# VectorE opens a tile's softmax sum with one add of two probability blocks, without a copy

### What is the reference?

```python
x = x + attn(layernorm(x))
x = x + ffn(layernorm(x))

def attn(inputs):                       # l = 2048, H = 16, D = 64
    q, k, v = split(inputs @ W_qkv)     # (b, l, H, D) each
    score = einsum('bihd,bjhd->bijh', q, k) / D ** 0.5
    masked_score = score * mask + 1e+30 * (mask - 1.0)
    wmat = softmax(masked_score, axis=2)
    return einsum('bijh,bjhd->bihd', wmat, v).reshape(b, l, H * D) @ W_out
```

### What was edited?

For every tile but the first (`first_dve < NB * t`: VectorE's share begins with a full unit) the copy of the first unit into `sum_dve` is left out. At the next unit one add takes both probability buffers and writes `sum_dve`. The count of `dve_added` goes up by one less per tile, and the first unit's buffer is released by that add. Tile 0, where VectorE begins with a diagonal unit, keeps its copy.

```diff
@@ attention: counts of dve_added @@
-            if dve_adds(n, s):
+            if dve_adds(n, s) and j == first_dve(n, t) < NB * t:
+                freed[n, s] = ("dve", dve_ops + 1)
+            elif dve_adds(n, s):
                 dve_before[n, s] = dve_ops
                 dve_ops += 1
                 freed[n, s] = ("dve", dve_ops)
@@ add_unit @@
+                    if j == first_dve(n, t) and d < 0:
+                        return
                     dve.wait_ge(exp_done, n * U + s + 1 + 2)
-                    if j == first_dve(n, t) and (t == 0 or d < 0):
+                    if j == first_dve(n, t) + 1 and first_dve(n, t) < NB * t:
+                        nc.vector.tensor_tensor(sum_dve[t % 2][:], probs[(s - 1) % PR][:], probs[s % PR][:],
+                                                ALU.add).then_inc(dve_added, 1)
+                        return
+                    if j == first_dve(n, t) and t == 0:
                         nc.vector.tensor_copy(sum_dve[t % 2][:], probs[s % PR][:]).then_inc(dve_added, 1)
                         return
```

### Where does the old version spend its time?

The page is one execution under the profiler, slowest core; times in us unless marked ns, Lnnn a source line. Parts: engine busy times, 40 slices in busy tenths (PEclk is TensorE's granted clock), DMA queues, the critical chain, the costliest instruction groups (busy, mean ns, idle before and its releaser), DMA issues. The chain is left out here.

```text
span 1899.6 us, 34290 instructions
## 1 busy us (share of the span) xinstructions
PE 1829.7 (96%) x13464; PEld 1123.3 (59%) x13464; DVE 1281.1 (67%) x2123; ACT 806.0 (42%) x982; POOL 978.3 (51%) x532
## 2 busy tenths in 40 slices
PE   7999998999999999999999999999999999998998
PEld 5877776555555555555555555555555555555897
DVE  5365652868676767776777768686767676747565
ACT  3222113454545454545454454545454545454221
POOL 1011001667665858575665656666758585746211
PEclk9999999999999999999999999999999999999999
DMA  5646445212121212212121312121212121023551
GB/s 208 224 179 232 167 156 210 68 36 78 47 67 47 73 46 68 62 58 68 46 74 45 82 49 79 35 79 45 69 47 73 47 68 52 24 74 106 178 190 56
DMA packets 150782, 171.33 MB, mean 90 GB/s; under 512 B 44618, under 2 KB 91744, under 8 KB 150624
## 3 DMA queue, kind: packets, MB, share of 16 engines
q1 hardware_dynamic: 150624, 169.15, 28.2%
HBM read 97.02 MB, written 71.57 MB: 89 GB/s over the span
## 5 line engine op out<-in xcount | busy, mean ns | idle before, releaser
L1017 DVE TENSOR_REDUCE f_part_max<-b_ring 128x1 f32<-128x512 f32 (+3 forms) x1200 | 674.6, 603 | 300.5 <-PE b_ring L850 205.4
L948 ACT ACTIVATE b_probs<-b_scores 128x1024 f32<-128x1024 f32 (+3 forms) x640 | 566.9, 898 | 614.2 <-PE b_scores L822 347.8
L1123 POOL TENSOR_TENSOR b_sum_pool<-b_sum_pool,b_probs 128x1024 f32<-128x1024 f32 x237 | 569.7, 2404 | 32.1 <-POOL b_sum_pool L1123 0.5
L1123 POOL TENSOR_TENSOR b_sum_pool<-b_probs 128x1024 f32<-128x1024 f32 x48 | 115.1, 2397 | 320.5 <-ACT b_probs L948 197.4
L822 PE MATMUL b_scores<-f_split 64*128 64x512 f32 (+2 forms) x1920 | 267.8, 381 | 10.5 <-ACT b_probs L948 8.7
L822 PE MATMUL b_scores<-b_split 64*128 64x512 f32 (+2 forms) x1920 | 267.7, 381 | 2.9 <-ACT b_probs L948 2.7
L886 PE MATMUL b_o_acc<-b_probs,f_v_in 128*64 128x512 f32 (+3 forms) x1280 | 270.2, 543 | 0.0
L886 PE MATMUL b_o_acc<-b_probs,b_v_in 128*64 128x512 f32 (+3 forms) x1280 | 269.0, 541 | 0.6 <-ACT b_probs L948 0.6
L1049 DVE TENSOR_TENSOR g_sum_dve<-g_sum_dve,b_probs 128x768 f32<-128x768 f32 (+3 forms) x243 | 233.8, 962 | 34.4 <-ACT b_probs L948 26.4
L822 PEld LDWEIGHTS b_scores<-b_split 64*128 64x128 f32 x1920 | 164.7, 185 | 51.3 <-issue 21.2
L822 PEld LDWEIGHTS b_scores<-f_split 64*128 64x128 f32 x1920 | 166.6, 186 | 47.4 <-issue 18.9
(11 more groups left out here) (135 smaller groups left out, 2293.2 us busy)
## 6 DMA issues: line engine op xcount, KB each, us to landing
f_raw<-k_t SPq DMA_DIRECT2D x32, 512.0 KB, 4.8
f_raw<-q_t SPq DMA_DIRECT2D x32, 512.0 KB, 5.8
g_recip<-r_t SPq DMA_DIRECT2D x128, 128.0 KB, 3.0
o_t<-g_o_norm SPq DMA_DIRECT2D x64, 256.0 KB, 2.0
q_t<-a_stage_a SPq DMA_DIRECT2D x32, 256.0 KB, 2.4
q_t<-a_stage_d SPq DMA_DIRECT2D x32, 256.0 KB, 2.0
k_t<-a_stage_a SPq DMA_DIRECT2D x32, 256.0 KB, 2.0
k_t<-a_stage_d SPq DMA_DIRECT2D x32, 256.0 KB, 2.0
```

Source lines behind the costliest of these rows:

```text
L948: nc.scalar.activation(probs[s % PR][:, :, off:], scores[s % 2][:, :, off:], ACT.Exp, scale=scale).then_inc(exp_done, 1)
L1017: nc.vector.tensor_reduce(part_max[:, h, ib, c:c + 1], rowwise[h][:, 0:width], AX.X, ALU.max).then_inc(chunk_reduced, 1)
L1123: nc.gpsimd.tensor_tensor(sum_pool[:], first, probs[s % PR][:], ALU.add).then_inc(pool_added, 1)
```

### How fast was the old version?

| | before |
|---|---|
| median of 3 runs | 1906.17 us (1901.45 to 1908.81) |
| the profiled execution's own time | 1901.56 us |
| its span in the trace | 1899.6 us |
| TensorE busy | 1829.7 us, 96% |
| VectorE busy | 1281.1 us, 67% |
| ScalarE busy | 806.0 us, 42% |
| GpSimd busy | 978.3 us, 51% |
| granted TensorE clock, mean | 0.994 |

### Faster or slower?

About level: a run takes 0.33% less time than it did.

| | before | with the change |
|---|---|---|
| median | 1905.37 us (6 runs, 1901.45 to 1908.81) | 1898.79 us (6 runs, 1897.56 to 1900.64) |
| the profiled execution's own time | 1901.56 us | 1897.91 us |
| span in the trace | 1899.6 us | 1895.9 us |
| VectorE busy | 1281.1 us | 1234.0 us |
| GpSimd busy | 978.3 us | 964.5 us |

The ratio is 0.9967, 95% interval 0.9956 to 0.9979: 6.6 us by the medians. The profiled execution of before was one of its quickest, so the two traces differ by 3.7 us only. The runs with the change also lie closer together, 3.1 us from lowest to highest against 7.4 us.

A forecast was written before the change was run, and what follows sets the result against it. The prediction took TensorE to bound the kernel, with VectorE time to spare. From 1906.2 us it took 3 us of TensorE's short waits and 1 us at the end of attention, giving 1902 us, 8 times in 10 between 1894 and 1908.

The forecast's parts named there:

- Nearly all of the freed VectorE time, 48 copies of 0.987 us, is off the path: Tiles 1 to 3 of all 16 items: dropping the copies frees VectorE of 47.4 us, nearly all without effect on the time.
- A smaller backlog of VectorE in tile 2 saves TensorE 3 us of its waits for the row maxima: Diagonal units: one short TensorE wait spared in each of 15 items, 7.3 us at the very most, 3 us counted on.
- a copy of 1.27 us: Case at 457.61 us: the reduction follows the copy with no idle time, so dropping it shrinks the diagonal units' backlog.
- A copy of 0.68 us in tile 1 of item 3, with 0.49 us of idle VectorE behind it, is off the path: Case at 608.87 us: VectorE idles 0.49 us until TensorE's next products, so what follows starts no earlier without the copy.
- 1 us at the end of attention: Last copy, 1.89 us, on the VectorE chain TensorE waits for: without it the next add starts some 1 us earlier.
- The way to a slower kernel, a later release of the first probability buffer: Release 1.2 us add later holds ScalarE's exponential, then TensorE: 0.25 us in 48 tiles, 12 us, 1918 us; not believed.

### Why was the prediction right in its number and wrong in its reason?

The main cause: the copy had to take turns with GpSimd, and that, not the 0.7 us of VectorE's time that it needs by itself, made the kernel slower. (Attention runs in 16 items, 0 to 15, each with four tiles of queries, 0 to 3; the change drops the copy of tiles 1 to 3.) With a reduction of 0.68 us in the place of each of the 48 copies the kernel took 1897.9 us beside 1905.9 us before, and no more than the 1898.8 us without anything there; with the copies back, and the new two-buffer add otherwise as changed, it took 1907.8 us beside 1907.75 us before. About half of the gain, 3.2 us (1.0 to 5.5), came with the change in tile 3 and the last item alone, where the traces put it in the last item and the hand-over to the projection; 2.5 us (0.2 to 4.8) came with the change in tile 1 of the other items alone.

- **The size.** The prediction was 1902 us, 1894 to 1908, most likely within 0.5%. The kernel took 1898.79 us against 1905.37 us, ratio 0.9967 (0.9956 to 0.9979). The number fell inside the range and the direction was right, but the gain was 6.6 us, not 4. That the two are so near is luck: of the 4 us, 3 were put where items 1 to 14 show no gain, and the gain came from tile 1, which was counted at nothing, and from the end, which was counted too low.
- **Nearly all of the freed VectorE time, 48 copies of 0.987 us, is off the path: right.** VectorE worked 47.1 us less and the kernel gained 6.6 us. The price was a mean over all 64 copies, with the 16 of tile 0 in it that stay and take 0.69 us; the 48 took 52.1 us. Tile 3, whose copies took 0.68 us in items 0 to 14, took 34.6 us with and without them.
- **A smaller backlog of VectorE in tile 2 saves TensorE 3 us of its waits for the row maxima: wrong, and the step that failed.** Those waits stayed, 17.5 and 17.3 us. In items 1 to 14 tile 2 took 28.31 us on average before and 28.37 with the change; with the change in tile 2 alone it took 28.34 us, and the ratio was 0.9991 (0.9980 to 1.0003), which tells it neither from nothing nor from 3 us. Only in item 0 was tile 2 shorter in each kernel without its copy, by 0.4 to 1.4 us. The prediction saw a copy of 1.27 us beside one of 0.68 and took the difference for a given. It was the sign of the cause: the same instruction on the same shape waited for GpSimd. Behind it stands the add of the first diagonal unit, which meets GpSimd's 1.28 us multiplication that normalises the tile before. Before, both started within 0.03 us of each other in 11 of 14 items, and it was a toss-up: the add took 1.21 us and the tile 27.8, or the add 2.34 and the tile 28.8. With the change the normalisation is first by 0.12 to 0.36 us in 11 of 14, the add takes 2.0 us or more and the tile mostly 28.35. What the bad draws gained, the good ones lost. With the change and this normalisation moved behind GpSimd's first add of the next tile, the add took 1.22 us and tile 2 27.8 in every item, and the kernel 1888.8 us beside 1907.75 us before.
- **A copy of 0.68 us in tile 1 of item 3, with 0.49 us of idle VectorE behind it, is off the path, and tile 1 gives nothing: wrong for tile 1.** In tile 1 of items 1, 5, 9, 11 and 13 the copy took 1.66 or 1.67 us, not 0.68, and the tile 18.05 to 18.07 us; without the copy these tiles took 17.84 or 17.85 us in four of the five and 18.81 us in the fifth. The tile 1 of item 3 itself took 18.23 us before and 17.81 with the change; why is not shown. With the change in tile 1 of items 0 to 14 alone the kernel was 2.5 us quicker, ratio 0.9987 (0.9975 to 0.9999).
- **1 us at the end of attention: the right place, too small.** TensorE's wait for VectorE at the hand-over to the projection fell from 5.5 to 4.4 us, as forecast. But all three copies of the last item were long, 2.87, 1.19 and 1.89 us, and from its tile 0 to the projection four kernels with them took 71.8 us on average and four without 68.6: 3.2 us in place of 1.
- **The way to a slower kernel, a later release of the first probability buffer: it didn't come.** TensorE's waits for exponentials ahead of its scores stayed (11.4 and 11.2 us), ScalarE's exponentials waited for VectorE's sums once, 0.2 us, and the kernel with the late release and the copies kept stood at 1.0002 (0.9989 to 1.0015).

The Trainium skill, page "SBUF — State Buffer", section "Who interferes with whom", says that VectorE and GpSimd have one pair of ports in common, which an instruction holds for its whole length: a VectorE copy in a two-port mode and an add with two inputs in SBUF compete for it, a `tensor_reduce` on trn2 never does, and whoever comes first makes the other wait. These traces agree in the instructions and in the blocking: reductions of 0.63 to 0.69 us beside GpSimd at work, copies of 0.68 to 2.88 us, opening adds of 1.22 to 2.35 us with the change, and the two draws of the tile 2 add. That whoever comes first makes the other wait shows where the starts lie 0.12 us or more apart; in the 11 tiles before where they lie within 0.03 us, GpSimd's recorded start is the earlier in all, and yet VectorE's add was done first in five.

### What carries over to other kernels?

When one group of instructions with one shape has a mean well above its median (here 987 against 694 ns), list its durations by place before you price it: the excess may be a wait for somebody, and removing or moving that meeting can be worth more than the work. Two engines that share a way into memory are to be scheduled against each other: moving one 1.28 us instruction of GpSimd in each of 15 items, on top of the change, gave more (11 us) than dropping 48 copies (6.6 us). A quick way to tell a wait from work is to put an instruction of equal length but another kind in the place of the removed one: the reductions here took as long as the undisturbed copies and cost nothing.

### What did the runs show of the hardware that was not expected?

- A VectorE add and a GpSimd multiplication of buffers in SBUF that started within 0.01 us ran one after the other, and either could be first: 2.34 and 1.27 us, or 1.21 and 2.36 us. It may be why the kernel's time spreads, by 7.4 us over 6 runs before, 3.1 us over 6 runs with the change, where the order is mostly settled, and 3.3 us over 5 runs with the normalisation moved; but with the reductions, where it is mostly settled too, 7 runs spread by 6.6 us, so this isn't shown.
- A copy that waits for GpSimd also holds GpSimd up: in tile 2 of item 2, three subtractions took 4.20 us with the copy beside them, 3.75 us without it and 3.74 us with a reduction in its place.
- A collision off the path is free: with the normalisation moved, opening adds of about 2.03 us in tile 3, against 1.22 us, left it at 34.6 us.
